# Attention scores by pairs of heads in one fused block of attention and routed experts

**Profiler page.** How to read it: one execution, slowest core, us unless ns; L and a number is a source line. 1 busy time by engine, 2 the same in 40 slices (tenths; PEclk the granted TensorE clock), 3 DMA queues, 4 the chain that set the end, 5 groups by cost and what they waited for, 6 DMA issues and landing times.

```text
span 290.4 us, 6418 instructions; the slowest of 8 cores (282.9 to 290.4 us)
## 1 busy us (share of the span) xinstructions
PE 241.3 (83%) x2467; PEld 206.8 (71%) x2467; DVE 206.5 (71%) x504; ACT 180.6 (62%) x361; POOL 98.9 (34%) x159
## 2 busy tenths in 40 slices
PE   0189739989887878898989999996899999996993
PEld 0178428778676676786879878784778889895892
DVE  3335884896865679756794898899887823689754
ACT  2436946977888889787980988865577622253300
POOL 3061443972411667711773393111112111321002
PEclk9999966999998899999999999999999999998899
DMA  5594000001000000000000000000000000001001
GB/s 122 187 282 139 2 0 2 1 2 37 1 2 2 1 3 0 2 0 2 2 0 3 0 3 2 0 2 0 3 2 0 2 3 2 0 0 39 0 2 36
DMA packets 5414, 6.49 MB, mean 22 GB/s; under 512 B 1188, under 2 KB 3620, under 8 KB 5384
## 3 DMA queue, kind: packets, MB, share of 16 engines
q1 hardware_dynamic: 5168, 6.06, 7.1%
q10 hardware_dynamic: 216, 0.02, 0.1%
HBM read 5.56 MB, written 0.52 MB: 21 GB/s over the span
## 4 chain that ended last, share of the span: by engine, by line
PE 53%; DVE 24%; issue 8%; ACT 8%; DMA 3%; POOL 2%; SPq 1%; POOLq 0%; DVEq 0%
PE ps_y L1113 9%; PE ps_scores L1092 6%; PE ps_scores L1093 5%; PE ps_work L1054 5%; PE ps_work L1056 4%; PE ps_work L1055 4%; DMA wcol<-in_k_rms_w 3%; PE ps_turned_k L1075 3%; DVE q_lo_alibi L1514 3%; DVE qk L1552 3%; PE ps_work L1175 3%; ACT probs L790 2%; PE ps_turned_q L1127 2%; DVE k_hi_lo L1529 2%; ACT q_hi_hi L802 2%
## 5 line engine op out<-in xcount | busy, mean ns | idle before, releaser
L790 ACT ACTIVATE probs<-ps_scores 128x384 f32<-128x384 f32 (+1 forms) x96 | 47.1, 524 | 35.3 <-PE ps_scores L1093 34.3
L651 POOL TENSOR_SCALAR_AFFINE_SELECT probs<-probs 128x384 f32<-128x384 f32 x64 | 28.2, 464 | 96.3 <-ACT probs L790 96.3
L1092 PE MATMUL ps_scores<-q_hi_hi,k_hi_lo 128*128 128x256 f32 (+2 forms) x128 | 45.7, 366 | 12.7 <-issue 8.1
L1113 PEld LDWEIGHTS ps_y<-v,probs 128*64 128x64 f32 x1280 | 40.1, 137 | 11.6 <-issue 10.7
L1113 PE MATMUL ps_y<-v,probs 128*64 128x66 f32 x1280 | 44.4, 224 | 3.5 <-DVE y_pair L1508 3.1
L662 POOL TENSOR_TENSOR rms<-msq,neg_half 128x8 f32<-128x8 f32 x24 | 40.9, 1703 | 2.0
L1093 PE MATMUL ps_scores<-q_lo_alibi,k_hi_alibi 68*128 68x256 f32 (+2 forms) x128 | 41.3, 333 | 0.0
L1092 PEld LDWEIGHTS ps_scores<-q_hi_hi,k_hi_lo 128*128 128x128 f32 x128 | 25.0, 196 | 19.3 <-issue 13.5
L1514 DVE SCALAR_TENSOR_TENSOR q_lo_alibi<-ps_turned_q,wqk,q_hi_hi 64x512 fp32r<-64x512 f32 x32 | 23.9, 747 | 16.6 <-ACT q_hi_hi L802 16.2
L854 ACT ACTIVATE sq<-ps_work 128x512 f32<-128x512 f32 x32 | 19.2, 600 | 12.6 <-PE ps_work L1056 12.3
L1093 PEld LDWEIGHTS ps_scores<-q_lo_alibi,k_hi_alibi 68*128 68x128 f32 x128 | 25.2, 197 | 2.1
(11 more groups left out here) (220 smaller groups left out, 492.9 us busy)
## 6 DMA issues: line engine op xcount, KB each, us to landing
hT<-in_gate_up_T SPq DMA_DIRECT2D x3, 256.0 KB, 6.1
dn<-in_down_T SPq DMA_DIRECT2D x1, 576.0 KB, 8.9
xin<-in_x SPq DMA_DIRECT2D x2, 256.0 KB, 3.3
hT<-in_Wk SPq DMA_DIRECT2D x2, 256.0 KB, 7.0
hT<-in_Wq SPq DMA_DIRECT2D x2, 256.0 KB, 7.5
probs<-in_WkT SPq DMA_DIRECT2D x1, 512.0 KB, 9.5
hT<-in_Wv SPq DMA_DIRECT2D x2, 256.0 KB, 9.2
wp<-in_Wproj SPq DMA_DIRECT2D x1, 512.0 KB, 9.1
```

Of the source, the lines that this page charges most:

```text
L651: last = pool.affine_select(out=v, in_=v, compare_op=ALU.is_ge, fill=0.0, base=0, pattern=[[0, len(cols)], [1, P]], channel_multiplier=-1)
L790: act.activation(pr[s % 2][:, c0:c0 + n], ps_s[(3 * s + k) % 2][:, skipped:skipped + n], ACT.Exp).then_inc(exp_ready, 1)
L1092: pe.matmul(dst, khl[s % 2][:, keys], qhh[s % 2][:, queries], start=True, stop=False)
L1113: last = pe.matmul(ps_y[rows_, i * P:i * P + VW], pr[h % 2][:, at:at + P // 2], vg[g][:, j, c:c + VW], start=(j == 0), stop=(j == i))
```

**Starting point.**

- time before, median (range): 291.83 us (289.81 to 293.86)
- the profiled execution, its own time: 292.15 us
- its span, slowest core (all cores): 290.4 us (282.9 to 290.4)
- granted TensorE clock, by core: 0.949 to 0.980 of full speed
- PE busy; PE weight loads: 241.3 us (83%); 206.8 us (71%)
- DVE busy: 206.5 us (71%)
- ACT busy: 180.6 us (62%)
- POOL busy: 98.9 us (34%)
- chain that ended last, by engine: PE 53%, DVE 24%, issue 8%, ACT 8%

**Reference program.**

```python
# x: (16, 512, 128); 16 heads of 64, 16 experts of 64, two shared; two sequences per core
h = layernorm(x)
q, k, v = rmsnorm(h @ Wq) * q_w, rmsnorm(h @ Wk) * k_w, h @ Wv          # (B, T, H, D)
omega_eff = softplus(omega) * slopes                                    # per head
gate = softplus(einsum('bthd,hd->bht', k, u_n) / sqrt(D))               # per head and key
bias = -max(i - j, 0) * omega_eff * gate[..., j]                        # causal, else -inf
attn = softmax(einsum('bihd,bjhd->bhij', q, k) / sqrt(D) + bias)
x = x + layernorm((attn @ v) @ Wproj)
x = x + layernorm(moe(layernorm(x)))         # top 4 of 16 experts in 2 of 4 groups, + shared
```

**Change tried.** Two heads are one unit. q and k of a pair are turned and split into high and low parts at once, over 128 partitions; head 0 of the pair lies in partitions 0 to 63, head 1 in 64 to 127. Each of the three split products is a matmul over 64 rows for each head, in turn for the two, into two banks. The position term is a fourth matmul over bf16 columns that are turned separately, twice a sequence. The scores have four banks and the probabilities four buffers; turned q, turned k, turned y and turned position columns share the three banks of all other pieces, in one fixed order. A head's product with v comes a pair later. The prologue and the two sequences are written out, with a table of pieces for each.

```diff
-            def turn_k(t, off, h):
-                for i in range(NT):
-                    last = pe.transpose(ps_k[0:AUG, i * P:(i + 1) * P], k_tok[:, i, h, :], ident[:, :])
-                last.then_inc(k_turned, 1)
+            def turn_pair(dst, tok, m):
+                for n in range(NT):
+                    last = pe.transpose(dst[:, n * P:(n + 1) * P],
+                                        tok[:, n, 2 * m:2 * m + 2, :].rearrange("p h d -> p (h d)"), ident[:, :])
+                return last
...
-                    dst = ps_s[(3 * s + k) % 2][:, c:c + n]
                     keys, queries = slice(j * P, (j + 1) * P), slice(T - n, T)
-                    pe.matmul(dst, khl[s % 2][:, keys], qhh[s % 2][:, queries], start=True, stop=False)
-                    last = pe.matmul(dst, kha[s % 2][:, keys], qla[s % 2][:, queries], start=False, stop=True)
+                    for lhs, rhs in ((kh, ql), (kl, qh), (kh, qh)):
+                        for b in range(2):
+                            pe.matmul(ps_s[n_unit % 2][b][:, c:c + n], lhs[half_of(b), keys], rhs[half_of(b), queries],
+                                      start=lhs is kh and rhs is ql, stop=False)
+                    last = []
+                    for b in range(2):
+                        last.append(pe.matmul(ps_s[n_unit % 2][b][:, c + n - WIDTH[j]:c + n], alT[m // 4][half_of(b), keys],
+                                              alQ[half_of(b), m % 4, T - WIDTH[j]:T], start=False, stop=True))
                     c += n
-                last.then_inc(scores_ready, 1)
+                for b in range(2):
+                    last[b].then_inc(scores_ready, 1)
...
-                act.activation(qhh[h % 2][half_of(h), :], ps_q[half_of(h), :], ACT.Copy,
-                               scale=wqk[half_of(h), 0:1]).then_inc(q_hi_ready, 1)
+                act.activation(q_hi[m % 2][:, :], bank(t, "tq", m)[:, :], ACT.Copy, scale=wqk[:, 0:1]).then_inc(q_hi_ready, 1)
-            def copy_q(t, off, h):
-                act.wait_ge(q_hi_ready, nth(t, off, H, h))
-                act.activation(qhh[h % 2][half_of(h + 1), :], qhh[h % 2][half_of(h), :].bitcast(F32),
-                               ACT.Copy).then_inc(q_hi_copied, 1)
...
-                act.activation(kha[h % 2][:, :], ps_k[0:AUG, :], ACT.Copy).then_inc(k_hi_ready, 1)
+                act.activation(k_hi[m % 2][:, :], bank(t, "tk", m)[:, :], ACT.Copy).then_inc(k_hi_ready, 1)
...
-                dve.scalar_tensor_tensor(out=qla[h % 2][0:D, :], in0=ps_q[half_of(h), :], scalar=wqk[half_of(h), 0:1],
+                dve.scalar_tensor_tensor(out=q_lo[m % 2][:, :], in0=bank(t, "tq", m)[:, :], scalar=wqk[:, 0:1],
...
-                dve.tensor_copy(khl[h % 2][0:D, :], kha[h % 2][0:D, :].bitcast(F32))
-                dve.tensor_tensor(khl[h % 2][D:2 * D, :], ps_k[0:D, :], kha[h % 2][0:D, :].bitcast(F32),
+                dve.tensor_tensor(k_lo[m % 2][:, :], bank(t, "tk", m)[:, :], k_hi[m % 2][:, :].bitcast(F32),
                                   ALU.subtract).then_inc(k_lo_ready, 1)
...
+            def free_bank(t, kind, i):
+                n = ALL_PIECES.index((t, kind, i)) - RING
+                if n >= 0:
+                    t0, kind0, i0 = ALL_PIECES[n]
+                    s_, per, num = consumed[kind0]
+                    pe.wait_ge(s_, nth(t0, offset(t0, kind0, i0), per, num(i0)))
...
+            def iteration(t):                     # TensorE
                 for s in range(H):
+                    m, b = s // 2, s % 2
+                    if b == 0:
+                        scores(t, m, 0)
+                        scores(t, m, 1)
+                    else:
+                        scores(t, m, 2)
+                    for kind, i in SLOTS[t][s][:PV_AFTER[b]]:
+                        piece(t, kind, i)
+                    if m >= 1:
+                        pv(t, 0, 2 * (m - 1) + b)
+                    elif t == 1:
+                        pv(t, -1, H - 2 + b)
+                    for kind, i in SLOTS[t][s][PV_AFTER[b]:]:
+                        piece(t, kind, i)
...
+FIRST_SLOTS = [
+    [("tq", 1), ("tk", 1), ("qk1", 2)],
+    [("qk1", 3), ("qk1", 4)],
+    [("tq", 2), ("tk", 2), ("qk1", 5)],
+    [("qk1", 6), ("qk1", 7), ("ty", 0)],
...
+    [("tq", 7), ("tk", 7), ("qk0", 7), ("gl", 0)],
+    [("v0", 0), ("v0", 1), ("ty", 5)],
+    [("v0", 2), ("tq", 0), ("tk", 0)],
+    [("v0", 3), ("al", 0), ("ty", 6)],
 ]
+PV_AFTER = (2, 0)
```

More of the change, by code:

```diff
@@ L90, with offset @@
 LATE_WEIGH = 8
[L92 to L102, removed]
+def offset(t, kind, i):
+    if t == -1:
+        return 1
+    if kind in ("xT", "qk0", "gl", "v0") or (kind in ("tq", "al") or kind == "tk") and i == 0:
+        return 1
+    if kind in ("qk1", "v1", "tq", "tk", "al") or kind == "ty" and i < 7:
+        return 0
+    return -1
 def nth(t, off, per, i):
     return t * per + (off * per + i + 1)
[L110 to L152, removed]
 def build(nc, x, Wq, Wk, Wv, WkT, Wproj, q_rms_w, k_rms_w, omega, u, router_wT, e_bias, gate_up_T, down_T,
@@ L473, in build, with half_of @@
         ROUTE_STEPS = 17
-        def half_of(h):
-            return slice((h % 2) * D, (h % 2 + 1) * D)
+        N_S = 3 * H
+        def half_of(b):
+            return slice(b * D, (b + 1) * D)
         def tile_of(i):
@@ L515, in build @@
         LATE_ORDER += [("wbc", 1, i) for i in range(NB - 1)]
-        LATE_PROJ_BANKS = [ps_w[0], ps_w[1], ps_s[0], ps_s[1]]
-        LATE_TURN_BANKS, LATE_DOWN_BANKS = (ps_q, ps_k), (ps_y, ps_q, ps_k)
+        LATE_PROJ_BANKS = LATE_BANKS
+        LATE_TURN_BANKS, LATE_DOWN_BANKS = ps_s[1], (ps_y, *ps_s[1])
+        EARLIER_BANK = ps_w[RING - 1]
         def late_bank(kind, h, i):
             return LATE_BANKS[LATE_ORDER.index((kind, h, i)) % len(LATE_BANKS)][:, 0:HT]
[L524 to L531, removed]
         W_CHUNKS = [("k", 0), ("q", 0), ("v", 0), ("k", 1), ("q", 1), ("v", 1)]
@@ L585, in _ @@
                 sp.dma_start(dst, src).then_inc(experts_in, 16)
[L587 to L606, removed]
+            sp.wait_ge(xres_ready, 1)
+            sp.dma_start(xin[:, :, :], x_v[1]).then_inc(x_loaded, 16)
+            sp.wait_ge(out_ready, 1)
+            sp.dma_start(out_v[0], normed[:, :, :]).then_inc(out_free, 16)
+            for k, part in enumerate(OUT_PARTS):
+                sp.wait_ge(late_ready, k + 1)
+                m = slice(part.start, part.stop)
+                sp.dma_start(out_v[1][:, m, :], out_last[:, m, :]).then_inc(out_free, 16)
             sp.wait_ge(out_free, 16 * (B - 1 + len(OUT_PARTS)))
@@ L726, in tail @@
                     late_rsqrt(name)
-            run(iteration, tail)
+            prologue()
+            iteration(0)
+            iteration(1)
+            tail()
         @block.scalar
@@ new lines, in prologue, with iteration @@
+            def prologue():
+                for kind, i in PROLOGUE:
+                    if (kind, i) == ("v0", 0):
+                        softplus(-1, 1, 0)
+                        first_roots(1)
+                    piece(-1, kind, i)
+                    if (kind, i) == ("qk0", 1):
+                        split_w("v", 0)
+                    if (kind, i) == ("qk0", 5):
+                        first_roots(0)
+            def iteration(t):
+                for s in range(H):
+                    m = s // 2
+                    if s % 2 == 0:
+                        for k in range(2):
+                            exps(t, m, k, 0)
+                            exps(t, m, k, 1)
+                    else:
+                        exps(t, m, 2, 0)
+                        exps(t, m, 2, 1)
+                    for kind, i in SLOTS[t][s]:
+                        piece(t, kind, i)
+                    if s == 3:
+                        softplus(t, 0, 1)
+                    if t == 0 and s == 13:
+                        softplus(t, 1, 0)
+                    if t == 0 and 0 <= s - GU_SLOT < len(GU_PIECES):
@@ L1132, in weights_split, with piece @@
                 pe.wait_ge(w1_low_ready if g else w_low_ready, W_CHUNKS.index((k, g)) % 3 + 1)
-            def piece(part, kind, i):
-                t, off, w = part.t, offset(kind), bank(part.t, kind, i)
-                free_bank(part, (kind, i))
-                if kind == "xT":
+            def piece(t, kind, i):
+                off, w = offset(t, kind, i), bank(t, kind, i)
+                free_bank(t, kind, i)
+                if kind == "tq":
+                    if i % 4 == 0:
+                        pe.wait_ge(qk_ready, nth(t, off, N_QK, (i // 4 + 1) * N_QK // 2 - 1))
+                    turn_pair(w, q_tok, i).then_inc(q_turned, 1)
+                elif kind == "tk":
+                    turn_pair(w, k_tok, i).then_inc(k_turned, 1)
+                elif kind == "ty":
+                    turn_y(t, off, i, w)
+                elif kind == "al":
+                    pe.wait_ge(alibi_ready, nth(t, off, 2, i))
+                    if t == -1:
```

(132 more changed lines are left out.)

590 lines of the change are left out of this document (188 added, 402 removed), and 21 rows, old and new, of tables (SECOND_SLOTS, SLOT_PIECES).

**Outcome.** The edit cost 1.1% of the run time.

The changed kernel takes 294.84 us (median of 11 runs, 292.39 to 305.76) beside 292.3 us before (10 runs). The ratio is 1.0112, with a 95% interval of 1.0057 to 1.0167: slower by about 1%. The ratio compares undisturbed executions only; in one of the 11 (305.76 us) the cores of one die ran at a lower granted clock. The work on two engines fell much as forecast, and the time did not.

What follows compares the result with a forecast made beforehand. No engine full where the heads run; ScalarE nearest in the first sequence (34.1 of 40 us), TensorE in the second (37.6 of 40). 292 - 12 - 9 + 2 = 273 us, 256 to 291 in 8 of 10 cases.

Steps and rivals of the forecast that it cites:

- Row-tiled matmuls run side by side: Score product: two heads' matmuls, on different array rows and into different banks, run concurrently, so a pair counts as 5504 columns.
- The doubt: Score product: whether the two heads' row-tiled matmuls run side by side, 2.5 us a pair, or take turns, 4.95 us.
- A pair's scores cost TensorE the same 2.5 us: TensorE's queue: a pair streams 5632 columns before and counts as 5504 after, 2.5 us both times.
- the 7 us saved by turning k half as often: TensorE turns k half as often: 16 x 0.44 = 7 us less.
- 36 us off ScalarE, under 38 off VectorE: q/k splits done once for two heads: ScalarE loses 36 us in all, VectorE some 38 less a few for position columns.
- 12 us back in the first sequence: First sequence, where ScalarE leads: of 18 us leaving ScalarE, about 12 us come back.
- 9 us back in the second sequence: Second sequence, where TensorE and the waits for VectorE set the pace: of 18 us leaving ScalarE, about 9 come back.
- the ring of three banks: Counted against the gain: each piece waits for ScalarE and VectorE on the third before it; no separate size given.
- 2 us more in the tail: Tail: both last heads multiply by v after the scores, plus 2 us.
- The strongest way to the other side: Row-tiled matmuls take turns: 4.95 us a pair, 39 us more, about 311 us; slower by over 2% given 0.17.

**Why the prediction was wrong.**

Forecast was 273 us, within 256 to 291, and faster; measured was 294.84 us, ratio 1.0112 (1.0057 to 1.0167). Step by step:

**Row-tiled matmuls run side by side: held.** The doubt was whether two heads' products over 64 rows each would take turns, for 39 us more. The trace shows six 512-column products passing in 0.89 us, where one takes 0.23. The Trainium skill (TensorE: Matmul & The Clock Gate, part on packing small matmuls) says that such tiles run at once; this case's trace agrees.

**A pair's scores cost TensorE the same 2.5 us: missed by a little, and it mattered.** By the chain of waits the scores took 2.6 us a pair before and 3.0 after. The first two products of a pair's scores pass in 0.33 us where the next two take 0.23, which is part of it. 16 pairs x 0.4 = 6 us eat nearly all of the 7 us saved by turning k half as often. Without the position product TensorE was busy 11.2 us less in the two sequences and they took 5.5 us less; by that rate the 6 us are worth an estimated 3 us. The Trainium skill (TensorEngine Tiling (Array Packing), Key Properties) says that a change of tiling mode drains TensorE, which would make the first products over 64 rows long; the trace agrees in direction (0.33 us in place of 0.23), and no run here took the cause apart. By this count TensorE's queue came out nearly as long as it was.

**36 us off ScalarE, under 38 off VectorE: held.** They lost 34 us and 32 us of busy time.

**12 us back in the first sequence: the number nearly held, the reason was not borne out.** The stage fell from 91.2 to 80.5 us; 1.3 us of that is a product with v that moved into the next stage. The forecast credited it to ScalarE, the busier of the two helpers. With ScalarE's saved time put back alone, and nearly its old busy time (73.9 us of 76.4), the stage rose by just 3.2 us. That the number came near is therefore in good part luck. With time put back on VectorE too, it rose to 95.9 us, but 11.2 us of that stage were waits of TensorE behind the lump in which the time was put back. What brought the rest of the gain, VectorE's relief or the four score banks and four probability buffers, stays open.

**9 us back in the second sequence: this is the step that failed.** The stage grew by 8.4 us, from 97.7 to 106.1, and that turned a gain into a loss. Two things were wrong in it.

First, the size could not be had. The forecast itself said that TensorE led there, and then gave back half of ScalarE's saving. TensorE was busy 90.7 of 97.3 us in that stage; with its queue no shorter, at most 6.6 us were free.

Second, and this is the main cause of the measured outcome, the new order of pieces made TensorE wait. Each engine takes its program in the order written; VectorE left one release standing for 3.6 us with its inputs ready, until the routing ahead of it was done. Turned q, k and outputs now share three PSUM banks with the gate and up products and all else, so TensorE cannot pass a piece until the one three back is released. Where VectorE's program had a layer norm, the longer position columns and the q/k scalings ahead of what TensorE needed next, TensorE had four waits of 1.0 to 1.5 us, 5.2 us in all, where the kernel before had one of 0.8. A fifth, of 3.6 us, stood behind 4 us of expert routing. That routing had held TensorE before the change too, in two waits of 2.0 and 1.4 us; now two gate and two up products followed it in place of one of each, and the last waited for the bank of the first. All idle stretches of TensorE over 0.15 us came to 10.2 us in place of 5.7 (means of 8 cores). After the waits the clock was granted at 1.2 GHz, for 10.7 us of the stage in place of 2.1. Between cores with 6.8 and with 13.7 us of it the stage differs by 2.2 us (104.8 to 107.0), so by that rate the added half clock is an estimated 2.7 us of the 8.4. With the 4.5 us of added waits that is 7.2 us; the rest is not accounted for.

The runs that changed the order alone show it. With the last routing steps one slot later and nothing else, the waits came to 8.1 us, the half clock to 4.7, the stage to 102.0 and the kernel to 291.15. With the position columns, layer norm and turned outputs moved as well, and two items of the tail exchanged, the waits came to 5.6 us, the half clock to 2.6, the stage to 97.6 and the kernel to 286.8, ratio 0.9835 (0.9792 to 0.9879). The prediction had named the ring of three banks, but gave it no price of its own, and said nothing of what stood ahead of the releases. The kernel before was not run in a better order. It waited behind the routing too, so it might gain from the first of these edits as well, and how much of the 1.65% belongs to the pairs of heads is open.

**2 us more in the tail: missed by half.** It grew by 4.2 us: a product with v of 1.32 us that moved behind the cut, and waits of TensorE for copies of turned outputs. With a product with v put ahead of a down product that waited for such a copy, the tail took 0.9 us less. The rest was read from the chain and not tested.

**The strongest way to the other side was the wrong one.** It was the array's concurrency, a property of the hardware. What happened was head-of-line waiting in a rewritten schedule.

What else stays open: the first product with the projection weights started at 15.1 us in place of 13.6 (means of 8 cores), and the changed kernel loads the position row into all 128 partitions (0.28 MB in place of 0.02 on one DMA queue). Whether the one causes the other was not tried. In the traces of four edits that leave the work up to there alone, the start lay between 14.6 and 16.6 us.

**What to carry to other kernels.**

Price a relief stage by stage, and cap it by what the leading engine leaves: its idle time in that stage, plus what its own queue loses. When a rewrite makes pieces share a ring of buffers, list for each piece the instruction that frees the buffer it needs, and look at what stands ahead of that instruction in its engine's program; long work that nobody waits for yet belongs behind the release. And when time is put back to find where a gain came from, spread it as the old work was: a lump of 2.1 us ahead of an instruction that TensorE needed measured mostly itself.

**What the runs showed of the hardware.**

- fp32r matmuls over the lower and the upper 64 rows, into two banks, pass in the time of one: six of 512 columns in 0.89 us, six of 256 in 0.41. bf16 ones do too (two of 512 columns in 0.23).
- They gained nothing here, where the products had been stacked over 128 and 68 rows: three products and a position product for each head, side by side for the two, cost 3.0 us a pair, two stacked ones for each head 2.6.
- A wait of 3.6 us on TensorE was followed by a stretch at 1.2 GHz in which the same scores took 1.58 us in place of 0.89. With the order mended the half clock of the stage went from 10.7 to 2.6 us.
